# One-hots beside the lookups, six looked-up tables in the first pair, and a table split in strict turn

**Profile.** How to read it: one execution, slowest core, us unless ns; L and a number is a source line. 1 busy time by engine, 2 the same in 40 slices (tenths; PEclk the granted TensorE clock), 3 DMA queues, 4 the chain that set the end, 5 groups by cost and what they waited for, 6 DMA issues and landing times.

```text
span 641.5 us, 14543 instructions
## 1 busy us (share of the span) xinstructions
PE 448.0 (70%) x6436; PEld 355.1 (55%) x6436; DVE 160.6 (25%) x655; ACT 134.5 (21%) x293; POOL 280.6 (44%) x295
## 2 busy tenths in 40 slices
PE   1526710685868696696867777596957878799787
PEld 0305500464646565585646666484746756588576
DVE  4515700050414123031412204041412205041111
ACT  3306200121221112022112213021211302132221
POOL 6770775364543636244633627344642646200000
PEclk9756955786777888797967979787977969699898
DMA  7423321112110201012110201112110111100000
GB/s 292 134 86 134 100 52 45 27 38 62 43 29 26 79 23 46 27 34 59 46 31 21 79 26 44 30 31 66 39 38 19 42 30 39 26 1 2 4 1 2
DMA packets 13680, 31.32 MB, mean 49 GB/s; under 512 B 5545, under 2 KB 6194, under 8 KB 13490
## 3 DMA queue, kind: packets, MB, share of 16 engines
q0 software_dynamic: 9216, 18.89, 11.0%
q1 hardware_dynamic: 4402, 11.50, 5.2%
HBM read 30.36 MB, written 0.01 MB: 47 GB/s over the span
## 4 chain that ended last, share of the span: by engine, by line
PE 66%; issue 27%; another core or an unknown queue 3%; ACT 2%; DMA 1%; DVE 1%; SPq 0%; ACTq 0%
PE p_hot L292 30%; PE pgram L306 14%; PE ph L337 10%; PE p_fetch L280 5%; PE pmix L348 4%; PE pmix L356 1%; ACT xt L569 1%; DMA emb<-tbl 1%; PE pmix L321 1%; ACT late L569 1%; PE p_hot L373 0%; PE pgram L382 0%; PE p_hot L337 0%; ACT h L623 0%
## 5 line engine op out<-in xcount | busy, mean ns | idle before, releaser
L260 POOL DMA_INDIRECT emb<-tbl,ids_sb x288 | 279.7, 971 | 269.6 <-PE p_fetch L280 151.5
L292 PE MATMUL p_hot<-onehot,parts 128*128 128x256 bf16 x1536 | 214.7, 300 | 43.4 <-issue 41.2
L292 PEld LDWEIGHTS p_hot<-onehot,parts 128*128 128x128 bf16 x1536 | 162.4, 107 | 88.8 <-issue 54.8
L306 PE MATMUL pgram<-xt 128*32 128x26 f32 x4096 | 93.7, 209 | 134.6 <-issue 129.6
L306 PEld LDWEIGHTS pgram<-xt 128*32 128x32 f32 x4096 | 69.3, 125 | 162.5 <-issue 155.0
L494 DVE TENSOR_SCALAR onehot<-ids,row_of 128x256 bf16<-128x256 int16 x512 | 106.5, 293 | 101.3 <-remote 65.4
L569 ACT ACTIVATE xt<-p_hot 128x256 f32<-128x256 f32 x64 | 41.3, 646 | 323.0 <-PE p_hot L292 190.1
L509 DVE STREAM_TRANSPOSE late<-pgram 128x832 f32<-128x832 f32 x16 | 16.8, 1050 | 214.5 <-issue 154.4
L569 ACT ACTIVATE xt<-p_fetch 128x512 f32<-128x512 f32 (+1 forms) x80 | 52.5, 658 | 55.2 <-PE p_fetch L280 51.2
L337 PE MATMUL ph<-late,w_sb 128*128 128x256 f32 (+1 forms) x180 | 53.4, 440 | 3.3 <-issue 2.2
L280 PE MATMUL p_fetch<-ident,emb 128*128 128x128 f32 x288 | 47.9, 281 | 6.7 <-issue 6.6
(11 more groups left out here) (49 smaller groups left out, 96.9 us busy)
## 6 DMA issues: line engine op xcount, KB each, us to landing
emb<-tbl,ids_sb POOLq DMA_INDIRECT x288
emb<-tbl SPq DMA_DIRECT2D x8, 512.0 KB
ids<-ids_hot SPq DMA_DIRECT2D x8, 512.0 KB
dense_sb<-dense_t SPq DMA_DIRECT2D x1, 1024.0 KB
w_sb<-w1p SPq DMA_DIRECT2D x1, 768.0 KB
w_sb<-w SPq DMA_DIRECT2D x1, 512.0 KB
w_sb<-w1a SPq DMA_DIRECT2D x1, 256.0 KB
w1b_sb<-w1b SPq DMA_DIRECT2D x1, 256.0 KB
```

The lines of the kernel that those rows point to most:

```text
L260: pool.indirect_dma_start(out=emb[:, i % PLACES, n, :], out_offset=None, in_=tables[f], in_offset=bass.IndirectOffsetOnAxis(ap=ids_sb[:, t ...
L292: last = pe.matmul(p_hot[:, at % 2, 0:WIDE], parts[:, table, part, v, :], onehot[:, at % RING, v, :], start=(part == 0 and v == 0), stop=( ...
L306: last = pe.matmul(pgram[SLOTS * q:SLOTS * q + SLOTS, half, c * NJ:c * NJ + NJ], xt[:, t % XT, first:first + SLOTS], xt[:, t % XT, first + ...
```

**Timings so far.**

- time, median of 3 runs: 640.93 us (638.06 to 642.21)
- the profiled execution: its time / its span: 643.33 us / 641.5 us
- PE / PE weight load busy: 448.0 us (70%) / 355.1 us (55%)
- DVE / ACT / POOL busy: 160.6 us (25%) / 134.5 us (21%) / 280.6 us (44%)
- granted TensorE clock, mean: 0.819
- HBM read: 30.36 MB

**Task.**

```python
e = jnp.stack([tbl_0[ids[:, 0]], ..., tbl_25[ids[:, 25]]], axis=1)      # (2048, 26, 128)
combined = jnp.concatenate([dense[:, None, :], e], axis=1)              # (2048, 27, 128)
inter = jnp.einsum('bfd,bgd->bfg', combined, combined)[:, TRIU_I, TRIU_J]
z = jnp.concatenate([dense, inter], axis=1)
h = jnp.concatenate([z, dense], axis=1)                                 # (2048, 607)
h = jnp.maximum(h @ W_top1 + b_top1, 0.0)                               # 512
h = jnp.maximum(h @ W_top2 + b_top2, 0.0)                               # 256
y = h @ W_top3                                                          # 1
```

**Change tried.** Three things. First, `NFIRST` falls from 8 to 6: for the first pair of tiles six tables are looked up and the last two are gathered with the other 18; the slots of features are laid out so that these two stand right behind the fetched ones. Second, VectorE makes the one-hots of the loop two before it flips and picks, each behind its own lookup, and two behind, in place of four behind. Third, in the split of the tables VectorE starts the first difference of a table only after the one-hot of the table before, and ScalarE rounds the next table after it has rounded the rest of this one.

```diff
--- before.py
+++ after.py
@@ -31,19 +31,16 @@
 FETCHED = [f for f in range(NE) if f not in LOOKED]
 NFETCH = len(FETCHED)
 
-SLOT_FEATURE = [0] + [f + 1 for f in FETCHED] + [f + 1 for f in LOOKED]
-
-NFIRST = 8
+NFIRST = 6
+
+SLOT_FEATURE = [0] + [f + 1 for f in FETCHED] + [f + 1 for f in LOOKED[NFIRST:] + LOOKED[:NFIRST]]
+HOT_SLOT = [SLOT_FEATURE.index(f + 1) for f in LOOKED]
 
 
 def groups_of(t):
 
-    slots = list(range(1, 1 + NFETCH))
-    groups = [slots[a:a + PER_GROUP] for a in range(0, NFETCH, PER_GROUP)]
-    if t < 2:
-        extra = list(range(1 + NFETCH + NFIRST, NF))
-        groups += [extra[a:a + PER_GROUP] for a in range(0, len(extra), PER_GROUP)]
-    return groups
+    slots = list(range(1, 1 + NFETCH + (NHOT - NFIRST if t < 2 else 0)))
+    return [slots[a:a + PER_GROUP] for a in range(0, len(slots), PER_GROUP)]
 
 
 
@@ -527,25 +524,24 @@
             for k in range(2):
                 dve.memset(pairs[:, k, PAIRS:KP * P], 0.0).then_inc(s_pads, 1)
             dve.wait_ge(s_row_of, 1)
-            first_rest(0)
             for n in range(NHOT):
-                if n + 1 < NHOT:
-                    first_rest(n + 1)
+                first_rest(n)
                 last_part(n)
                 make_hot_until(n, n + 1)
 
-            looked = NFIRST
-            made = make_hot_until(NHOT, looked + RING)
+            made = make_hot_until(NHOT, NFIRST + RING)
             dve.wait_ge(s_part[2], NHOT)
             for t in range(1, TILES):
+                made = make_hot_until(made, made + 1)
+                made = make_hot_until(made, made + 1)
                 if t % 2 == 0 and t >= 4:
                     relu2(t // 2 - 2)
                 flip(t - 1)
                 pick(dve, copy, t - 1, RECTS[0::2], 0)
                 if t % 2 == 0 and t >= 4:
                     put_y(t // 2 - 2)
-                looked += NHOT // 2
-                made = make_hot_until(made, looked + RING)
+                made = make_hot_until(made, made + 1)
+                made = make_hot_until(made, made + 1)
                 if t == 2:
                     dve.wait_ge(s_weights, 16 * LOADS)
                     dve.tensor_tensor(w1_sb[:, KP, :], w1_sb[:, KP, :], w1b_sb[:], ALU.add).then_inc(s_w1, 1)
@@ -605,7 +601,7 @@
                     free_x(2 * k + 1)
                 t = 2 * k % XT
                 rows = xt[:, t:t + 2, 0:P * NF].rearrange("p t (g q f) -> p t q g f", q=Q, f=NF)
-                copy(rows[:, :, :, :, 1 + NFETCH + table],
+                copy(rows[:, :, :, :, HOT_SLOT[table]],
                      p_hot[:, at % 2, 0:WIDE].rearrange("p (t q g) -> p t q g", t=2, q=Q)).then_inc(s_x_hot, 1)
 
             def copy_pairs(t):
@@ -626,9 +622,9 @@
 
             round_table(0)
             for n in range(NHOT):
+                round_rest(n)
                 if n + 1 < NHOT:
                     round_table(n + 1)
-                round_rest(n)
                 if n == 2:
                     copy_dense(0)
                 if n >= 2:
```

**Outcome.** The edit cost 1.5% of the run time.

| | before | after |
|---|---|---|
| time, median of 10 runs | 639.9 us (636.45 to 642.97) | 649.42 us (647.75 to 652.03) |
| span of the profiled execution | 641.5 us | 648.7 us |
| ratio after / before, 95% interval | | 1.0152 (1.0124 to 1.0179) |
| PE / DVE / ACT / POOL busy, us | 448.0 / 160.6 / 134.5 / 280.6 | 446.3 / 159.5 / 134.3 / 281.8 |
| mean granted TensorE clock | 0.819 | 0.813 |

The account below looks back on a forecast made before the run. The prediction took TensorE and its supply of instructions to bound the kernel. Two lookups fewer less four added transposes gave 4.8 us, other terms nothing: 640.9 - 4.8 = 636 us, stated as 635.5 us, range 620 to 647.

Parts of the forecast that it names:

- Bound by TensorE and its supply of instructions: Most of the span: TensorE busy 70%, its idle time mostly "issue", 129.6 us ahead of the gram products alone.
- Two lookups fewer take 5.4 us off: Start, ahead of the first gram product: two lookups fewer save 5.4 us, four transposes give 0.6 back, 4.8 us net.
- GpSimd issues four more gathers with room to spare: First pair of tiles: four more gathers of about 1.25 us each on GpSimd, no copy added, priced at nothing.
- The split without overlap runs hidden: Table split at the start: about 5.3 us a table instead of 4.2, hidden while TensorE crawls from 22 to 54 us.
- One-hots around the flip: 0 us: Loop over the tiles: one-hots made two before and two after the flip move work inside VectorE's slack, 0 us.
- The way to slower that was named: Start: crawl catches a free stretch, some twenty more instruction pairs at 0.7 us or more each, 651 us; slower by over 1%: 0.19.
- The last step of the forecast: Whole kernel: the sum 640.9 - 4.8 = 636 us was followed by a predicted time of 635.5 us.

**Why the prediction was wrong.**

The prediction was 635.5 us, in a range of 620 to 647; the kernel took 649.4 us where 639.9 us were measured before.

Two steps failed. The split of the eight looked-up tables into bfloat16 parts, one table strictly after the other, was said to run hidden and was priced at nothing; it held GpSimd's gathers back, with a stop of 21.2 us in place of 15.5. And two lookups fewer were said to take 5.4 us off the path; the path led through GpSimd's gathers, and the first flip (VectorE's transpose of the first tile's products) came 9.0 us later instead of 4.8 us earlier.

The main cause: in the first 130 us GpSimd's gathers set the pace, not TensorE's matmuls, and the change lengthens GpSimd's schedule. GpSimd issues gathers in bursts, back to back, one per 1.25 us. Some way into a burst TensorE begins to crawl. It then starts instructions only on a grid of 0.70 us and leaves many of its places empty: 48 matmuls and weight loads in the 35 us from 78 to 113 us before. The crawl ends 1.3 to 8.7 us after GpSimd stops. In all eight traces the first flip came 17.6 to 24.9 us behind the end of the last burst of twelve gathers or more. With GpSimd stopped behind the first tile's 18 gathers, the lookup that had crawled until 54.3 us was done at 30.8 us. Of the gathers, those behind the first two tiles wait until the last table is split, because they land in the space where the tables are staged for the split, and the turn-by-turn split made that stop 21.2 us long where it had been 15.5 us. With a staging buffer of their own for the tables, and all else as changed, the kernel took 636.7 us where it took 650.8 us without and the kernel before took 640.5 us; with only the split order put back the ratio to before was 1.0002 (0.9950 to 1.0054), and 1.005 by the medians of all runs. The kernel before was not run with a staging buffer of its own, so how much that buffer gains by itself is open.

The 9.0 us by which the first flip came later add up from GpSimd's timeline in the two profiled executions. The sum is an account of these two and not a price list: the same stop was 11.3 us in the kernel with only the loop's one-hots moved, which differs from the one before only behind the long bursts.

- The first burst has 40 gathers in place of 36 (two tables for each of two tiles) and ends at 53.75 in place of 49.60 us: 4.15 us.
- The stop behind it is 21.2 in place of 15.5 us: 5.7 us.
- The second burst has 36 in place of 34 gathers, 45.5 in place of 43.1 us: 2.4 us.
- TensorE, with two lookups fewer in its way, is further along in its program when the second burst ends, and reaches the first flip 17.7 in place of 20.9 us later: 3.3 us back.

Point by point:

- "Bound by TensorE and its supply of instructions" was right as far as it went, but nothing was made to answer for the supply. The crawls were read as belonging to TensorE, with the remark that nothing in the trace releases them. GpSimd's row in the same windows shows what they follow, though no wait names it: 22 gathers in the 32 us from 22 to 54, none in the 11 us from 54 to 65, 25 in the 35 us from 78 to 113.
- "Two lookups fewer take 5.4 us off" took the free stretch between the crawls as the path, six lookups from 55 to 76 us (the first of them took 4.6 us, the others 2.7 to 2.8). The matmuls did go (4.6 us of busy time), but the wait for GpSimd behind them took their place. The kernel with eight lookups again and the rest of the change took a ratio of 1.0116 against 1.0152: the six lookups by themselves cost about 0.4% and gain nothing, though the two intervals overlap (1.0072 to 1.0160 and 1.0124 to 1.0179).
- "GpSimd issues four more gathers with room to spare" was wrong for the start. Six gathers more come before the second burst ends, 1.25 us each.
- "The split without overlap runs hidden" was wrong. Its size was nearly right (5.06 us a table against 3.85, predicted 5.3 against 4.2), and lookups waited for their one-hots only 1.8 and 2.4 us; what it delays is the release of the staging space, and with it the second burst. The last three tables behind the first crawl carried that delay.
- "One-hots around the flip: 0 us" held within what was measured. Alone in the kernel before they gave a ratio of 1.0018 (0.9972 to 1.0065).
- The way to slower that was named (a crawl that catches twenty more pairs of instructions, 651 us) came close to the number and missed the mechanism: the crawl was extended by GpSimd's schedule, not moved along TensorE's program. Its sum does not close either: 651 us is 15 us above the 636 us forecast, not above the time before, and twenty pairs of instructions at twice 0.7 us are 28 us. That it came close is luck. The last step of the forecast, from 636 to 635.5 us, has no term.

Open: why TensorE is held back by gathers, and why only some way into a burst. The first burst begins at 2.9 us and TensorE runs freely to 22 us in the kernel before and in the changed one, while with the split put back six lookups were done by 43.8 us of one burst that began at 2.9 us; a burst of 12 gathers from 90 to 106 us in the kernel with its own staging buffer made only gaps of up to 1.0 us. It was not taken apart whether the issuing of gathers does it or their transfers.

Instructions fetched from memory are not what ran short in the kernel before. The Trainium skill ("Advanced Engine Details and Errata", ISA Cache) gives the instruction cache a line size of 16 KB, 256 instructions. The trace agrees on the size: the instruction queue moved 0.84 MB in 51 transfers, 16 KB each. In the crawls themselves (22 to 54 and 78 to 113 us before) that queue moved nothing. It had nothing that TensorE was waiting for: behind the first crawl TensorE ran 67 matmuls and 66 weight loads freely from 54 to 64.5 us, and the queue's first transfer came at 64.6 us; behind the second it ran 105 and 104 in the 4 us to 117.5, where the next transfer came.

The gathers' rows end with their issue: the Trainium skill ("Perfetto Trace Analysis", DMA Instruction — SWDGE (GPSIMD)) says that the profiled end of such a gather is the end of descriptor generation, not of the transfer. Their transfers do not explain why a crawl outlasts the burst, though: before, the rows end at 49.6 and 108.2 us and the transfers by about 51 and 109.5 us, and the crawls last until 54 and 113.5 us.

ScalarE's rows show a second effect. Its copy of the second lookup started at 53.8 us before and 56.9 us after, though the last matmul of that lookup ends at 22.4 and 19.3 us in TensorE's rows. With the split put back, the copy of the sixth lookup started at 96.8 us behind matmuls that end at 43.8 us, and TensorE's first product, which waits for that copy, at 97.5 us. In the free stretch of that kernel a copy starts within 0.1 us of the end of its lookup. So in a burst the word that TensorE has finished also reaches ScalarE tens of microseconds late, or TensorE's rows do not tell when its work was done; no run takes the two apart.

Nor was it tried whether the many short gaps of 0.46 us in the gram products later on, 129.6 us of "issue" in all gram products before, come from the short bursts beside them.

**What to carry to other kernels.**

When an engine shows "issue" gaps that nothing releases, lay the other engines' timelines over the same windows, GpSimd's gathers first, and treat what begins and ends with the gaps as a suspect that one added wait can test. Before moving work off a busy engine onto one that looks idle on average, follow the idle engine's stops in the stretch where the change acts: here each gather added and each microsecond added ahead of the release of the staging space moved the start. A buffer shared between a short early phase and a long queue behind it makes the early phase's last step critical even when its own consumers wait for nothing.

**What the runs showed of the hardware.**

- Gathers issued back to back by GpSimd, one per 1.25 us, hold TensorE, some way into a burst, to starts on a grid of 0.70 us (2.60 us idle and 0.20 us busy per recorded gram matmul at the worst). From 57 to 120 us in the kernel with the stopped GpSimd, 47 gathers stood beside 35 matmuls. The crawl began 19 us into the first burst and 10.5 us into the second before, 9 us into the second with the stopped GpSimd, and 44 us into the one burst with the split put back. DMA traffic without gathers at a DMA share of 0.61 (54 to 65 us before) did not: 72 matmuls in 11 us.
- The granted clock follows: 0.50 to 0.55 in the crawls (the level of 1.2 GHz), 1.00 between 65 and 75 us, where TensorE had been busy for some microseconds. With the stopped GpSimd the first gaps, between 22 and 28 us, stood at 1.00. The clock was a consequence and not the cause of the crawl.
- The end of a lookup can reach ScalarE late in a burst: 31.4 us late for the second lookup before (22.4 to 53.8 us), 37.5 us after (19.3 to 56.9 us), by TensorE's rows.
- The same kernel can differ by over 1% from one execution to the next: with the split order put back ten runs lay between 644.0 and 655.8 us, and nineteen of the kernel before on that chip between 642.6 and 652.0 us. That the start makes the difference is not shown.
